# Table-lookup FFN with adapters on one core: where the weight scales come from, and who adds x to the result

### What is the reference?

```
W   = centroids[4-bit codes of weight_packed] * repeat(scales, 64, axis=1)     # (out, in), 16 centroids
Bx  = x . B[id]^T            # (8, 256, 16)
h   = Bx . A[id]^T           # (8, 256, 1024)
out = x + h . W^T
```

### Which lines change?

The scales of steps 0 to 3 come by broadcasting loads, placed ahead of x in the queue; those of steps 4 to 7 are still spread by matmul, and the split into parts moves to ScalarE's and GpSimd's steps 1 and 2 (the raw rows lie in the buffer of the last x chunk meanwhile). ScalarE now makes the low match in every step and the high one in steps 3, 5, 7, 8, 9, 10, 12 and 14. For result chunks 0 to 4, ScalarE copies the first half out of PSUM and a transfer that GpSimd issues adds it to x in SBUF; VectorE adds the other halves. Four chunks of Bx move by a step; ids, one centroid group and the adapter constants are loaded from GpSimd's queue; ScalarE's table load comes at the start; three filler matmuls ahead of step 0 are gone. (Declarations of tiles and semaphores are cut where they say nothing more.)

```diff
 
-LOW_ON_ACT = [s for s in range(1, STEPS)]
-HIGH_ON_ACT = [s for s in range(STEPS // 2, STEPS)]
-
-BX_AT = {1: (0,), 2: (1,), 3: (2,), 4: (3, 4), 5: (5, 6), 6: (7,)}
+LOW_ON_ACT = [s for s in range(STEPS)]
+HIGH_ON_ACT = [3, 5, 7, 8, 9, 10, 12, 14]
+
+COPIED = 5
+
+ADDED = [(c, h) for c in range(CH) for h in range(2) if h or c >= COPIED]
+
+BX_AT = {1: (0, 1), 2: (2,), 3: (3,), 4: (4,), 5: (5,), 6: (6, 7)}
...
 
-SPREAD = 2 * ST
+SCALE_PIECES = [(0, 2), (2, 4), (8, 12), (12, STEPS)]
+
+SPREAD = range(ST, 2 * ST)
...
 WARM_UP = 16
-KEEP_WARM = 3
...
         w_sb = sb("w_sb", [P, 2, SUB * OQ], F32)
-        scale_f32 = sb("scale_f32", [XP * SR, SUB * OQ], F32)
-        scale_left = sb("scale_left", [XP * SR, SUB * OQ], F32)
-        scale_mid = sb("scale_mid", [XP * SR, SUB * OQ], BF16)
+        scale_sb = sb("scale_sb", [P, STEPS, SUB * OQ], F32)
         scale_parts = sb("scale_parts", [XP * SR, SUB * OQ], BF16)
-        pick_row = sb("pick_row", [P, SPREAD, 2, P // 2], BF16)
-        scale_sb = sb("scale_sb", [P, 2, SUB * OQ], F32)
-        scale_late = sb("scale_late", [P, STEPS - SPREAD, SUB * OQ], F32)
+        pick_row = sb("pick_row", [P, len(SPREAD), 2, P // 2], BF16)
         an_sb = sb("an_sb", [P, D], F32)
         bn_sb = sb("bn_sb", [P, D], F32)
+
+        scale_f32 = x_sb[0:XP * SR, CH - 1, 0:SUB * OQ]
+
+        scale_left = bn_sb[0:XP * SR, 0:SUB * OQ]
+        scale_mid = bn_sb[0:XP * SR, SUB * OQ:3 * OQ].bitcast(BF16)
...
+
+        y_sb = (an_sb, bn_sb)
...
-        def load_scales(queue, parts):
-
-            for k in parts:
-                queue.dma_start(scale_f32[k * SR:(k + 1) * SR, :], scales.rearrange("q s n -> (q s) n")).then_inc(s_sc, 16)
-
-        def load_late_scales(queue, qt):
+                                bass.AP(cent.tensor, low, [[CPG, KK], [high - low, 2], [1, 2]])).then_inc(done, 16)
+
+        def load_scales(queue, piece):
+
+            u0, u1 = SCALE_PIECES[piece]
             for q in range(2):
-                queue.dma_start(scale_late[q * P // 2:(q + 1) * P // 2, qt * ST - SPREAD:(qt + 1) * ST - SPREAD, :],
-                                scales[q, qt * ST:(qt + 1) * ST, :].partition_broadcast(P // 2)).then_inc(
-                                    s_late[qt - SPREAD // ST], 16)
+                queue.dma_start(scale_sb[q * P // 2:(q + 1) * P // 2, u0:u1, :],
+                                scales[q, u0:u1, :].partition_broadcast(P // 2)).then_inc(s_sc[piece], 16)
+
+        def load_scale_rows(queue):
+
+            for k in range(XP):
+                queue.dma_start(scale_f32[k * SR:(k + 1) * SR, :], scales.rearrange("q s n -> (q s) n")).then_inc(s_rows, 16)
 
         @block.sync
         def _(sp):
             def load_x(c):
                 sp.dma_start(x_sb[:, c, :], xT[c * P:(c + 1) * P, :]).then_inc(s_x[c], 16)
 
-            load_centroids(sp, (0, 1))
+            load_centroids(sp, (0, 1), s_cent)
             sp.dma_start(an_sb[:, :], A).then_inc(s_a, 16)
             load_words(sp, 0)
             sp.dma_start(bn_sb[:, :], Bn).then_inc(s_b, 16)
-            load_scales(sp, (0, 1, 2))
+            load_scales(sp, 0)
             load_words(sp, 1)
-            for c in range(4):
+            load_scale_rows(sp)
+            load_scales(sp, 1)
+            for c in range(5):
                 load_x(c)
             load_words(sp, 2)
-            for c in range(4, CH):
+            for c in range(5, CH):
+                if c == CH - 1:
+                    sp.wait_ge(s_split, 1)
                 load_x(c)
-            load_late_scales(sp, 2)
-            load_late_scales(sp, 3)
+            load_scales(sp, 2)
+            load_scales(sp, 3)
             y_out = outT.rearrange("(c q) t -> q c t", q=P)
-            for i in range(2 * CH):
-                c, n = i // 2, i % 2 * HALF
+            def store(c, h):
+                n = h * HALF
+                sp.dma_start(y_out[:, c, n:n + HALF], x_sb[:, c, n:n + HALF]).then_inc(s_out, 16)
+
+            def store_added_by_dma(c):
+                sp.wait_ge(s_added[c % 2], 16 * (c // 2 + 1))
+                store(c, 0)
+
+            for i, (c, h) in enumerate(ADDED):
                 sp.wait_ge(s_res, i + 1)
-                sp.dma_start(y_out[:, c, n:n + HALF], x_sb[:, c, n:n + HALF]).then_inc(s_out, 16)
+                store(c, h)
+                if 0 < c < COPIED:
+                    store_added_by_dma(c - 1)
+                if i == COPIED:
...
 
+            def split_scales_first():
+
+                act.wait_ge(s_own, 1)
+                for q in range(2):
+                    nc.scalar.activation(pick_row[:, :, q, :], con[:, C_RANK + SPREAD.start:C_RANK + SPREAD.stop].unsqueeze(2)
+                                         .broadcast_to([P, len(SPREAD), P // 2]), ACT.Copy,
+                                         scale=own[:, q:q + 1]).then_inc(s_pick, 1)
+                act.wait_ge(s_rows, 16 * XP)
+                nc.scalar.activation(scale_parts[:, :], scale_f32[:, :], ACT.Copy).then_inc(s_first, 1)
+
+            def split_scales_second():
+                mid = slice(SR, 2 * SR)
+                act.wait_ge(s_split, 1)
+                nc.scalar.activation(scale_mid[:, :], scale_left[:, :], ACT.Copy).then_inc(s_mid, 1)
+                act.wait_ge(s_mid, 1)
+                nc.scalar.activation(scale_parts[mid, :], scale_mid[mid, :], ACT.Copy).then_inc(s_parts, 1)
+
             def copy_scales(step):
-                if step >= SPREAD:
+                if step not in SPREAD:
                     return
-                act.wait_ge(s_sps, step + 1)
-                if step >= 2:
-                    act.wait_ge(s_w, step - 1)
-                nc.scalar.activation(scale_sb[:, step % 2, :], ps[:, Y_BANK + step % 2, :], ACT.Copy).then_inc(s_scp, 1)
+                act.wait_ge(s_sps, SPREAD.index(step) + 1)
+                nc.scalar.activation(scale_sb[:, step, :], ps[:, Y_BANK + step % 2, :], ACT.Copy).then_inc(s_scp, 1)
...
 
+            def copy_y(c):
+
+                act.wait_ge(s_y, 2 * c + 1)
+                if c >= 2:
+                    act.wait_ge(s_added[c % 2], 16 * (c // 2))
+                nc.scalar.activation(y_sb[c % 2][:, :], ps[:, Y_BANK:Y_BANK + 2, :].rearrange("p b n -> p (b n)"),
+                                     ACT.Copy).then_inc(s_copied, 1)
+
             act.dma_start(con[:, 0:C_ADAPTER], consts[:, 0:C_ADAPTER].rearrange("(g k) n -> k g n", g=GROUPS)).then_inc(s_con, 16)
-            load_centroids(act, (2, 3))
-            act.dma_start(ids_sb[:, :], ids.partition_broadcast(P)).then_inc(s_ids, 16)
-            act.dma_start(con[:, C_ADAPTER:NCONST], consts[:, C_ADAPTER:NCONST]).then_inc(s_sides, 16)
-            mid = slice(SR, 2 * SR)
-            act.wait_ge(s_sides, 16)
-            act.wait_ge(s_own, 1)
-            for q in range(2):
-                nc.scalar.activation(pick_row[:, :, q, :], con[:, C_RANK:C_RANK + SPREAD].unsqueeze(2)
-                                     .broadcast_to([P, SPREAD, P // 2]), ACT.Copy, scale=own[:, q:q + 1]).then_inc(s_pick, 1)
-            act.wait_ge(s_sc, 16 * XP)
-            nc.scalar.activation(scale_parts[:, :], scale_f32[:, :], ACT.Copy).then_inc(s_first, 1)
-            act.wait_ge(s_split, 1)
-            nc.scalar.activation(scale_mid[:, :], scale_left[:, :], ACT.Copy).then_inc(s_mid, 1)
-            act.wait_ge(s_mid, 1)
-            nc.scalar.activation(scale_parts[mid, :], scale_mid[mid, :], ACT.Copy).then_inc(s_parts, 1)
+            load_centroids(act, (2,), s_cent)
+            act.wait_ge(s_zeros, 1)
+            nc.scalar.activation(early[:, :], zeros[:, 0:1], ACT.Relu)
 
             act.wait_ge(s_ag, 1)
             nc.scalar.activation(asel[:, :, :].rearrange("p c n -> p (c n)"),
...
             act.wait_ge(s_nvalue, 2)
             for step in range(STEPS):
-                if step:
-                    copy_scales(step - 1)
                 if on_act(step, HIGH):
                     compare(step, HIGH)
+                if step == max(BX_AT) + SLOTS_OF_MATCHES:
+                    act.wait_ge(s_own, 1)
+                    act.wait_ge(s_bx, 1)
+                    for b in range(BPG):
+                        nc.scalar.activation(bxs[:, b * SEQ:(b + 1) * SEQ], ps[:, BX_BANK, b * SEQ:(b + 1) * SEQ],
+                                             ACT.Copy, scale=own[:, b:b + 1]).then_inc(s_bxs, 1)
+                if step % ST == SLOTS_OF_MATCHES and step > ST:
+                    copy_m(step // ST - 1)
+                for c in Y_AT.get(step - SLOTS_OF_MATCHES, ()):
+                    copy_y(c)
+                if on_act(step, HIGH):
+                    copy_scales(step - 2)
                 if on_act(step, LOW):
                     compare(step, LOW)
+                if not on_act(step, HIGH):
+                    copy_scales(step - 2)
+                if step == 2:
+                    split_scales_second()
                 if step == 1:
                     act.wait_ge(s_bg, 1)
```

(132 more changed lines are left out.)

### What does the profiler show before the change?

One profiled execution on the slowest core, in us unless ns is written; L12 is line 12 of the kernel. 1 busy time (PEld: TensorE's weight loads), 2 busy tenths in 40 slices (PEclk: granted clock), 3 DMA queues, 4 the chain that ended last, 5 costly groups with the idle time before them and its releaser, 6 DMA issues.

```text
span 91.4 us, 1905 instructions
## 1 busy us (share of the span) xinstructions
PE 78.2 (86%) x779; PEld 37.0 (41%) x779; DVE 76.2 (83%) x131; ACT 58.8 (64%) x48; POOL 4.6 (5%) x11
## 2 busy tenths in 40 slices
PE   5990699795999999999999499999999799998400
PEld 2330697123354444444444244342544355464100
DVE  0064999999999999999969699999999989595850
ACT  0000858279992995637079999999999999901000
POOL 1000139200000000000000000000000000000000
PEclk9999579999999999999999999999999999999975
DMA  0659999999999999999500002808392561947695
GB/s 7 86 224 345 246 428 419 419 423 416 423 423 409 427 427 258 197 229 226 122 4 0 0 11 113 346 0 335 124 396 70 210 249 72 380 183 290 276 402 240
DMA packets 5400, 22.52 MB, mean 246 GB/s; under 512 B 1072, under 2 KB 1328, under 8 KB 3984
## 3 DMA queue, kind: packets, MB, share of 16 engines
q1 hardware_dynamic: 4800, 22.22, 66.9%
q10 hardware_dynamic: 592, 0.18, 0.9%
HBM read 14.01 MB, written 8.39 MB: 245 GB/s over the span
## 4 chain that ended last, share of the span: by engine, by line
PE 57%; DVE 17%; ACT 11%; DMA 6%; issue 3%; ACTq 2%; DVEq 1%
PE ps L514 20%; PE ps L538 12%; PE ps L574 10%; ACT match L266 9%; PE ps L559 8%; DMA ids_sb<-ids 6%; DVE match L400 5%; PE ps L532 5%; DVE x_sb L429 4%; PE ps L551 2%; DVE code L379 2%; ACTq L216 1%; ACT scale_sb L276 1%; DVEq L110 1%; ACTq L284 1%
## 5 line engine op out<-in xcount | busy, mean ns | idle before, releaser
L514 PE MATMUL ps<-match,table 128*32 128x512 bf16 x512 | 31.5, 380 | 3.0 <-ACT match L266 2.3
L266 ACT ACTIVATE match<-code,value,nvalue 128x2048 bf16<-128x2048 uint16 x15 | 31.4, 2094 | 1.7 <-DVE code L379 1.7
L400 DVE TENSOR_SCALAR match<-code,value 128x2048 bf16<-128x2048 uint16 x41 | 30.7, 803 | 0.4
L514 PEld LDWEIGHTS ps<-match,table 128*32 128x32 f16 x512 | 12.6, 96 | 24.4 <-issue 6.4
L429 DVE TENSOR_TENSOR x_sb<-ps,x_sb 128x1024 f32<-128x1024 f32 x16 | 18.8, 1218 | 2.9 <-PE ps L574 2.8
L266 ACT ACTIVATE match<-code,ntop,value 128x2048 bf16<-128x2048 uint16 x8 | 16.8, 2096 | 0.0
L538 PE MATMUL ps<-w_sb,asel 128*128 128x256 f32 x48 | 13.6, 405 | 0.0
L574 PE MATMUL ps<-bxs,m_sb 32*128 32x512 f32 x64 | 10.3, 640 | 0.4 <-ACT m_sb L282 0.4
L538 PEld LDWEIGHTS ps<-w_sb,asel 128*128 128x128 f32 x48 | 8.1, 189 | 5.7 <-issue 4.7
L379 DVE TENSOR_SCALAR code<-words 128x1024 uint16<-128x1024 uint16 x24 | 8.6, 421 | 0.1
L559 PE MATMUL ps<-x_sb,bsel 128*32 128x512 f32 x64 | 8.1, 601 | 0.0
(11 more groups left out here) (51 smaller groups left out, 36.1 us busy)
## 6 DMA issues: line engine op xcount, KB each, us to landing
x_sb<-xT SPq DMA_DIRECT2D x8, 1024.0 KB, 18.1
outT<-x_sb SPq DMA_DIRECT2D x16, 512.0 KB, 2.8
scale_late<-scales SPq DMA_DIRECT2D x4, 512.0 KB, 29.4
words<-packed SPq DMA_DIRECT2D x1, 1024.0 KB, 18.1
words<-packed SPq DMA_DIRECT2D x1, 768.0 KB, 7.8
an_sb<-A SPq DMA_DIRECT2D x1, 512.0 KB, 3.9
bn_sb<-B SPq DMA_DIRECT2D x1, 512.0 KB, 7.2
words<-packed SPq DMA_DIRECT2D x1, 256.0 KB, 5.7
```

Source lines behind the costliest of these rows:

```text
L266: nc.scalar.activation(match[:, slot, j].rearrange("p n q o -> p (n q o)"), code[:, par, half_of].rearrange("p n q u o -> p (n q u o)"), A ...
L400: nc.vector.tensor_scalar(match[:, step % SLOTS_OF_MATCHES, j].rearrange("p n q o -> p (n q o)"), code[:, par, half_of].rearrange("p n q u ...
L514: last = nc.tensor.matmul(ps[t * KK:(t + 1) * KK, W_BANK[slot], :], table[:, j, k, :], columns, start=(j == ORDER[0] and k == 0), stop=(j ...
```

### How fast was the old version?

| | before |
|---|---|
| median of 3 runs | 92.85 us |
| profiled execution, its time | 93.21 us |
| profiled execution, its span | 91.4 us |
| PE (TensorE matmuls) busy | 78.2 us (86%) |
| DVE (VectorE) busy | 76.2 us (83%) |
| ACT (ScalarE) busy | 58.8 us (64%) |
| POOL (GpSimd) busy | 4.6 us (5%) |
| moved by DMA | 22.52 MB |

### Faster or slower?

Change in run time: +8.0%.

The changed kernel took 100.49 us (median of 4 runs, 100.0 to 100.9), the kernel before 92.79 us in the same comparison: a ratio of 1.0802, 95% interval 1.0708 to 1.0895. It is slower by about 8%. Ratios leave out executions that took over 1.5% longer than the fastest of their kernel; medians and ranges count all.

A forecast was written before the change was run, and what follows sets the result against it. TensorE was taken to set the time from step 2, ScalarE from step 3; about 1.5 us of old stalls goes, about 1.5 us of new waits comes, start's lead leaves 0 to 0.5 us: 92.6 us, between 90.4 and 95.0.

The forecast's parts named there:

- the start's lead: Start: VectorE's first matches and the look-up of step 1 about 2.5 us earlier, used up by about step 8.
- the tail isn't touched: End of the kernel: the time behind the last matmul was taken to stay as it was.
- ScalarE as the new limit: From step 3: four more matches up to step 7, 8.4 us, make ScalarE the limit.
- The 4.2 us a step: From step 3: ScalarE's time a step, averaged over both kinds of step.
- The stall that I had foreseen at the second result chunk: TensorE waits about 2 us for ScalarE's copy, queued behind two matches of step 10; recovered in part later.
- the strongest way to slower: Result chunks: ScalarE's order, with adding transfers starting late, stalls each by 0.4 us, then about 95 us; slower by over 2% 0.24.
- a relief for the result chunks: Result chunks wait for VectorE's adds; five of these adds, 1.22 us each, go away.

### Why was the prediction wrong: no term for x's arrival, none for the DMA engines?

The forecast was no change, 92.6 us, at most 95.0. The changed kernel took 100.49 us against 92.79. Two causes make the 7.1 us between the two spans (91.4 and 98.5 us), and one gain stands against them. The tail is the time from VectorE's last add to the end:

| | us | shown by |
|---|---|---|
| TensorE waits in step 1 for x chunks 0 and 1, and runs at the lower clock behind it | +5.75 | last add at 91.93 us; with the Bx pieces moved out of step 1, at 86.18 |
| tail behind the last add, 6.6 instead of 3.2 us | +3.35 | 3.2 or 3.3 us in every kernel without adding transfers, 6.6 to 7.3 us in every one with them |
| what the rest of the change gains up to the last add | -2.0 | last add at 86.18 us with the Bx pieces later, 88.18 before |

**The main cause: Bx pieces in a step that runs before x is there.** The prediction reckoned the start's lead by engine times alone and had no term for x. The first look-up came 3.8 us earlier and the work behind the look-up of step 1 6.1 us earlier (16.02 against 22.08 us; I had said about 2.5), so TensorE asked for x chunk 0 at 17.1 us and not at 23.4. Meanwhile 1.05 MB of scale loads had gone ahead of x in the queue: chunk 0 landed at 20.5 us, where before it had landed at 15.9 us, long before its use. And the change put chunk 1 into the same step. TensorE waited 3.45 us for chunk 0 and 0.35 us for chunk 1, and the granted clock fell from 1.00 to 0.50 (1.2 of 2.4 GHz) over 20 to 25 us, so that two Bx pieces took 1.93 us each instead of 1.07 and the look-up of step 2 took 3.01 instead of 1.91 us. TensorE takes its work in order: the look-up of step 2 stood behind both pieces, and VectorE's next unpacking and ScalarE's next match stood behind that look-up (ScalarE idled 5.65 us there). With the Bx pieces moved out of step 1 to the steps behind it and nothing else changed the kernel took 94.88 us instead of 100.49, so this one line is worth 5.6 us. In the traces of kernels with both pieces in step 1 the look-up of step 3 started between 28.26 and 30.57 us, as the lower clock lasted longer in some; with the pieces later, at 23.48 us. Of the 5.75 us at the last add, 5.0 us were there at the first result chunk; the rest came in a second stretch at the lower clock (0.50 over 62 to 64 us), which the kernel with the later pieces did not have. The profile's page of the kernel before had the warning: its DMA share is full from 7 to 43 us, so bytes put ahead of x delay x, and an earlier start does not bring it sooner.

The scale loads by themselves do not lose against the kernel before: with the loads and the new start alone, and the old steps for Bx (one chunk in step 1), the kernel took 91.91 us, a ratio of 0.9875 [0.9797, 0.9952] to the kernel before, in spite of a wait of 3.43 us for chunk 0. How the loss divides between the two chunks is seen only roughly: the look-up of step 3 started at 23.48 us with no chunk in step 1, at 26.89 with one (in that kernel, whose ScalarE work is the old one) and at 29.47 with two. The changed kernel with one chunk in step 1 was not run.

**The step "the tail isn't touched" was false.** I had left the time behind the last matmul as it was. The queue of GpSimd's transfers (the software queue) took 14.8% of a 98.5 us span, 14.6 us of all 16 engines. Without adding transfers it took 0.6% of 90.1 us, 0.5 us. The five adding transfers of 0.52 MB hence cost about 14 us of all engines, 2.8 us each. A plain store of the same size costs 1.3 us, an estimate from 218 GB/s at a share of 0.54 between 60 and 68 us of the kernel before, so 404 GB/s when full. Sixteen stores and five adding transfers are by that about 35 us of full DMA engines; with the first store at 60.4 us, the end can't lie much before 95 us. Before, 21 us of stores fitted into the 36 us from 55.65 to the end. Windows of the two kernels show it, before and then after (the last three numbers are TensorE's granted clock, the DMA share and GB/s):

```profile
68.00:78.00 10.00, 9.52 (x124) 5.02 (x116) 9.51 (x13) 10.00 (x7) 0.00 (x0) 1.00 0.43 171
```

```profile
68.00:78.00 10.00, 9.44 (x116) 4.78 (x112) 8.94 (x15) 9.08 (x7) 1.90 (x2) 1.00 1.04 289
```

The share more than doubles, the bytes grow by 1.7. An adding transfer took 5.3 to 8.3 us to land, and the plain stores 5.3 us instead of 2.8. Also, SyncE stores in order, and the fifth added half, issued by GpSimd at 80.55 us, held two finished stores behind it until 88.4 us. The order was not tested by itself; the DMA share was near 1.0 from 68 to 88 us, and dropped only there:

```profile
88.00:90.00 2.00, 1.18 (x9) 0.31 (x8) 1.76 (x3) 0.28 (x1) 0.00 (x0) 1.00 0.58 229
```

That is 0.8 us of idle engines (0.42 of 2 us), an estimate of what the order cost of the 3.35 us.

The Trainium skill, "DMA: Bandwidth & Descriptors", section "SWDGE vs HWDGE vs iDMA", says that accumulating transfers are possible only on GpSimd's software path and that both paths feed the same 16 engines. The trace agrees on the sharing: the SyncE stores' landing time nearly doubled. The Trainium skill, "DMA: Bandwidth & Descriptors", section "Anatomy of one DMA — SWDGE (gpsimd) path", gives a fit of 2.0 us plus bytes over 436 GB/s for a transfer issued by GpSimd; an estimate by it is 3.2 us for 0.52 MB. The shortest adding transfer took 5.3 us in the changed kernel and 4.7 us in the kernel before with the copies and adding transfers alone, so the measurement decides.

**ScalarE as the new limit was right in kind, and too small.** I had said that the four extra matches eat the lead of the start by about step 8, and that the copies stall a result chunk by about 2 us. The 4.2 us a step that I reckoned for ScalarE is the price of a step with two matches. Steps 3 to 7 hold eight matches of 2.09 us, with the copies about 3.7 us a step (an estimate), less than the 4.0 us that a step takes TensorE. With the wait for x taken away (Bx pieces out of step 1), the lead over the kernel before was 4.8 us at the look-up of step 3, 3.2 us at the first result chunk and 1.5 us at the second, so the matches eat about a third and the copy of M, queued behind two matches (1.64 us), most of the next. The stall that I had foreseen at the second result chunk came as this wait for M, 1.68 us in the changed kernel; the chunk itself waited for no copy of a result. In the kernel before with the copies and adding transfers alone such a copy did stall it, by 3.56 us, and a clock drop came on top (look-up 3.17 us instead of 2.18); that kernel took 102.69 us, a ratio of 1.1016 [1.0911, 1.1121]. With the Bx pieces out of step 1, moving the copy of M ahead of a match as well gave 94.9 us against 94.88 us: no gain, as ScalarE's later work came no sooner. The 95 us that I had named as the strongest way to slower leaned on late adding transfers stalling TensorE; they delayed the stores.

**What VectorE's lighter load gains is not shown.** The forecast counted the five adds that leave VectorE as a relief for the result chunks, and VectorE's busy time did fall, from 76.2 to 69.7 us. With its adds given back (75.2 us) the tail shrank by 3.4 us and the kernel took 99.74 us, only 0.75 us less, as the last add came 3.1 us later (95.01 instead of 91.93 us). But 1.1 us of that were there at the look-up of step 3, before any add, and 2.5 us more came with a longer stretch at the lower clock around the second result chunk; TensorE waited for no add in either kernel. Why that stretch was longer stays open.

### What carries over to other kernels?

When a change makes the start faster, set its new demand times against the landing times of the loads: an operand that the slow start had covered becomes the limit, and an in-order engine turns one early request into a delay of everything behind it. Before work is handed to DMA, add up the engine-time of all transfers from the first store to the end; price an adding transfer from a trace and not as a plain copy. Try the parts of a composite change one by one: here one part alone was 1.2% faster, while one line of another, the steps of the Bx pieces, was worth 5.6 us.

### What did the runs show of the hardware?

- A transfer that adds 0.52 MB from SBUF into SBUF took about 2.8 us of all 16 DMA engines, some 2.1 times a plain store of that size (1.3 us, an estimate from GB/s and share). Beside such transfers the plain stores took 5.3 us to land instead of 2.8.
- A hole of 3.5 us in TensorE's work (17.1 to 20.6 us) was followed by a granted clock of 0.50 over 20 to 25 us; a look-up of 32 matmuls then took 3.01 us instead of 1.9, and between 1.90 and 3.64 us in the other kernels with such a hole there. A hole of 3.56 us in the middle of the kernel before with the copies did the same (3.17 us). Shorter holes went either way: behind waits of 0.75 and 1.68 us the clock was 0.50 over 62 to 64 us of the changed kernel, behind waits of 2.11 and 1.68 us it stayed at 1.00 in the kernel with the copy of M moved ahead.
- Taking 0.52 MB from ahead of two x chunks in one queue brought the first 2.9 us earlier and the second not at all (23.2 us against 22.9). The bytes now issued behind the second chunk moved before it was complete: 238 GB/s at a DMA share of 1.07 from 19 to 22 us, against 414 GB/s from 17 to 19 us.
